# Routing a mixture of experts in tiles of 108 partitions by 3 tokens instead of 81 by 4

### Which function is being tuned?

```python
h = tok(x, ...)                                  # patches -> 49 tokens per image
h = concatenate([h, txt], axis=1)                # (32, 81, 128)
h = h + attn(layernorm(h), ...)
h = h + ffn(layernorm(h), ...)                   # out

def ffn(x, g1, g2, W1, b1, W2, b2):
    v1, i1 = top_k(xt @ g1, 2);                    w1 = softmax(v1)
    v2, i2 = top_k(einsum('td,gde->tge', xt, g2), 2); w2 = softmax(v2)
    c1, c2 = one_hot sums of i1 with w1, of i2 with w2
    hid = relu(einsum('td,gedh->tgeh', xt, W1) + b1)
    y = einsum('tgeh,gehd->tged', hid, W2) + b2
    return einsum('tgd,tg->td', einsum('tged,tge->tgd', y, c2), c1)
```

### What does the change do?

A routing tile is now 108 partitions by 3 tokens, the same 324 tokens. For that, `r` is written to DRAM in three parts (8, 8 and 16 images) at the start of routing and read back as `rr` in runs of three tokens. Sums and statistics run on `rr`. The blank fill moves from routing to the middle of attention (after the fifth of eight weight loads, in the same queue). The expert results are ordered by token and then by pick. The last stage loads them in eight transfers of 108 runs of 6 KB, without a ring, into the place of the first expert weights; VectorE does all additions, and two queues store. Semaphores of the first stage are cleared so that their numbers can be used again.

```diff
# attention
+                if c == CHUNKS // 2:
+                    sp.wait_ge(q["blank_ok"], 1)
+                    sp.dma_start(slots_dram.rearrange("(e p) f -> p e f", p=REGION)[0:PART],
+                                 blank[:, :].unsqueeze(1).to_broadcast([PART, GE + 1, SLOT])).then_inc(q["blank_out"], 16)
+            sp.wait_ge(q["blank_out"], 16)
...
+            pool.sem_clear(spent)
# route
-QUAD_STORES = 16 * QUAD * PICKS
+ROWS = 108
+COLS = QUAD * N // ROWS
+WIDE = COLS * QUADS
+QUAD_STORES = 16 * COLS * PICKS
...
-        rows = [sb(f"rows{k}", [N, QUAD, PICKS, SLOT]) for k in range(2)]
+        rows = [sb(f"rows{k}", [ROWS, COLS, PICKS, SLOT]) for k in range(2)]
...
-            sp.dma_start(slots_dram.rearrange("(e p) f -> p e f", p=REGION)[0:PART],
-                         blank[:, :].unsqueeze(1).to_broadcast([PART, GE + 1, SLOT])).then_inc(q["blank_out"], 16)
-            sp.wait_ge(q["blank_out"], 16)
+            h1_rows = h1_dram.rearrange("b n d -> (b n) d")
+            for n, (lo, hi) in enumerate(parts):
+                mine = slice(lo // COLS * QUAD, hi // COLS * QUAD)
+                sp.dma_start(h1_dram[mine].rearrange("b n d -> n b d"), r[:, mine, :]).then_inc(q[f"h1_out{n}"], 16)
...
+            for n, (lo, hi) in enumerate(parts):
+                sp.wait_ge(q[f"h1_out{n}"], 16)
+                for t in range(lo // COLS, hi // COLS):
+                    rows_t = h1_rows[QUAD * N * t:QUAD * N * t + QUAD * N, :]
+                    sp.dma_start(rr[:, COLS * t:COLS * t + COLS, :],
+                                 rows_t.rearrange("(p c) d -> p c d", c=COLS)).then_inc(q[f"rr_in{n}"], 16)
...
-                for b in range(QUAD):
+                for b in range(COLS):
                     for k in range(PICKS):
                         nc.gpsimd.indirect_dma_start(
                             out=slots_dram, out_offset=bass.IndirectOffsetOnAxis(ap=slot[u][:, k, b:b + 1], axis=0),
                             in_=rows[u][:, b, k, :], in_offset=None).then_inc(scattered[u], 16)
...
-            variances(dve, nc, r, st, mean, gap, rstd, q, parts[:2])
+            variances(dve, nc, rr, st, mean, gap, rstd, q, parts[:2], ["rr_in0", "rr_in1"], unroll=2 * COLS,
+                      arrivals=lambda n: 16 * (parts[n][1] - parts[n][0]) // COLS)
# combine
-        RING = 4
-        parts = [ctx.enter_context(nc.sbuf_tensor(f"parts{k}", [N, PICKS, QUAD, D], F32)) for k in range(RING)]
...
+        def load(eng, t):
+            rows = results_dram[QUAD * N * PICKS * t:QUAD * N * PICKS * (t + 1), :]
+            eng.dma_start(parts[0:ROWS, RUN * t:RUN * t + RUN],
+                          rows.rearrange("(p f) d -> p (f d)", p=ROWS)).then_inc(parts_in[t], 16)
...
+            for t in range(0, QUADS, 2):
+                load(sp, t)
+            for t in range(0, QUADS, 2):
+                store(sp, t)
...
         def _(dve):
...
             for t in range(QUADS):
-                add(pool, nc.gpsimd, t, t % RING, SHARE, QUAD, summed_pool)
+                dve.wait_ge(parts_in[t], 16)
+                at = rr[:, COLS * t:COLS * t + COLS, :]
+                for k in range(PICKS):
+                    if k > 0:
+                        dve.wait_ge(summed, PICKS * t + k)
+                    nc.vector.tensor_tensor(at, at, picks[:, COLS * t:COLS * t + COLS, k, :], ALU.add).then_inc(summed, 1)
```

More of the change, by code:

```diff
@@ L131, in patch_tokens @@
         stored = [sem(f"stored{k}") for k in range(2)]
+        numbers = range(borders_zero.num, stored[-1].num + 1)
         block = ctx.enter_context(nc.Block())
@@ L557, in _ @@
             add_bias(G - 1, 1)
+    return numbers
 HEADS, DK = 8, 16
@@ L569, with attention @@
 KPAD = 2 * N - 1
-def attention(nc, h_dram, txt, wide, wout_sb, b_cols, bout_row, mix, response, r, fetch_experts):
+def attention(nc, h_dram, txt, wide, wout_sb, b_cols, bout_row, mix, response, r, fetch_experts, slots_dram, spent):
     with ExitStack() as ctx:
@@ L609, in attention @@
         oT = [sb(f"oT{k}", [D, N]) for k in range(2)]
+        blank = sb("blank", [PART, SLOT])
         def banks(name, n=1):
@@ L745, in _ @@
         def _(pool):
+            pool.sem_clear(spent)
             nc.gpsimd.memset(ident[:, :], 0.0).then_inc(q["setup_pool"], 1)
+            nc.gpsimd.memset(blank[:, :], 0.0).then_inc(q["blank_base"], 1)
             nc.gpsimd.memset(mask[:, :], DK ** -0.5).then_inc(q["setup_pool"], 1)
@@ L769, in _ @@
             rstds(pool, nc, rstd, half, q, parts)
+            pool.wait_ge(q["blank_base"], 1)
+            nc.gpsimd.memset(blank[:, D:D + 1], SKIP).then_inc(q["blank_ok"], 1)
             def fetch(f, u, first):
@@ L1004, in _, with variances @@
             chunk(CHUNKS - 1, last=True)
-def variances(dve, nc, x, st, mean, gap, rstd, q, parts, loaded=(), done=0):
+def variances(dve, nc, x, st, mean, gap, rstd, q, parts, loaded=(), done=0, unroll=8, arrivals=lambda n: 32):
     for n, (lo, hi) in enumerate(parts, done):
         if loaded:
[L1016 to L1019, removed]
+            dve.wait_ge(q[loaded[n - done]], arrivals(n))
+        with dve.Fori(lo // unroll, hi // unroll) as j:
+            for u in range(unroll):
+                here = bass.ds(unroll * j + u, 1)
                 nc.vector.bn_stats(st[:, here, :].rearrange("p o s -> p (o s)"),
@@ L1073, with route @@
 ROUTE_STEPS = RESULT
-def route(nc, r, g1, g2, b2, slots_dram, tab_base, tab_expert, tab_skip):
+def route(nc, r, rr, h1_dram, g1, g2, b2, slots_dram, tab_base, tab_expert, tab_skip):
     with ExitStack() as ctx:
@@ L1095, in route @@
         b2_sb = sb("b2_sb", [GE, D])
[L1096 to L1103, removed]
-        rows = [sb(f"rows{k}", [N, QUAD, PICKS, SLOT]) for k in range(2)]
-        xT = [sb(f"xT_d{k}", [D, QUAD * N]) for k in range(2)]
@@ L1106, in route @@
[L1106 to L1136, removed]
+        st = sb("st_d", [ROWS, WIDE, 6])
@@ new lines, in route @@
+        mean = sb("mean_d", [ROWS, WIDE])
+        gap = sb("gap_d", [ROWS, WIDE])
+        rstd = sb("rstd_d", [ROWS, WIDE])
+        half = sb("half_d", [ROWS, WIDE])
+        shift = sb("shift", [ROWS, WIDE])
+        parts = ((0, 2 * COLS), (2 * COLS, 4 * COLS), (4 * COLS, WIDE))
+        xn = sb("xn_d", [ROWS, COLS, D])
+        rows = [sb(f"rows{k}", [ROWS, COLS, PICKS, SLOT]) for k in range(2)]
+        xT = [sb(f"xT_d{k}", [D, COLS * ROWS]) for k in range(2)]
+        place = sb("place", [ROWS, WIDE, PICKS])
@@ new lines, in route @@
+        order = sb("order", [ROWS, EXPERTS])
+        region = sb("region", [ROWS, GE])
+        before = sb("before", [ROWS, ROWS], BF16)
+        ones_b = sb("ones_b", [ROWS, ROWS], BF16)
+        ones_f = sb("ones_f", [ROWS, 1])
+        top = sb("top_d", [ROWS, 2, COLS, 9])
+        below = sb("below", [ROWS, COLS, 9, EXPERTS])
+        ranked = sb("ranked", [ROWS, COLS, 9, EXPERTS])
+        left = sb("left", [ROWS, COLS, 9, EXPERTS])
+        winner = sb("winner", [ROWS, 2, COLS, 9])
+        hot = sb("hot", [ROWS, 2, COLS, 9, EXPERTS])
@@ new lines, in route @@
+        margin = sb("margin", [ROWS, COLS, 9])
+        odds = sb("odds", [ROWS, COLS, 9])
+        part = sb("part", [ROWS, 2, COLS, 9])
+        either = sb("either", [ROWS, COLS, 9, EXPERTS])
+        chosen = sb("chosen", [ROWS, COLS, GE], BF16)
+        split = sb("split", [ROWS, 2, COLS, 9, EXPERTS])
+        share = sb("share", [ROWS, 2, 2, COLS, GROUPS])
+        gates = [sb(f"gates{k}", [ROWS, COLS, GE]) for k in range(2)]
+        gates_T = [sb(f"gates_T{k}", [GE, COLS * ROWS]) for k in range(2)]
@@ new lines, in route @@
+        slot_row = sb("slot_row", [ROWS, COLS, GE])
+        by_expert = sb("by_expert", [ROWS, 2, COLS, GE])
+        by_group = sb("by_group", [ROWS, 2, COLS, GROUPS])
+        picked = sb("picked", [ROWS, 2, 2, COLS, GROUPS])
+        slot_f = sb("slot_f", [ROWS, PICKS, COLS])
+        shares = sb("shares", [ROWS, PICKS, COLS])
+        slot = [sb(f"slot{k}", [ROWS, PICKS, COLS], I32) for k in range(2)]
+        added_f = sb("added_f", [ROWS, GE])
+        running = sb("running", [ROWS, GE], BF16)
@@ L1169, in _ @@
         def _(sp):
[L1170 to L1175, removed]
-            sp.dma_start(slots_dram.rearrange("(e p) f -> p e f", p=REGION)[0:PART],
-                         blank[:, :].unsqueeze(1).to_broadcast([PART, GE + 1, SLOT])).then_inc(q["blank_out"], 16)
-            sp.wait_ge(q["blank_out"], 16)
+            h1_rows = h1_dram.rearrange("b n d -> (b n) d")
+            for n, (lo, hi) in enumerate(parts):
+                mine = slice(lo // COLS * QUAD, hi // COLS * QUAD)
+                sp.dma_start(h1_dram[mine].rearrange("b n d -> n b d"), r[:, mine, :]).then_inc(q[f"h1_out{n}"], 16)
+                if n == 0:
+                    sp.dma_start(gate_w[:, 0:GROUPS], g1).then_inc(q["gates_in"], 16)
+                    sp.dma_start(gate_w[:, GROUPS:].rearrange("d (g e) -> d g e", g=GROUPS),
```

(125 more changed lines are left out.)

44 lines of the change are left out of this document (21 added, 23 removed).

### What did one profiled run look like?

The page is one execution under the profiler, slowest core; times in us unless marked ns, Lnnn a source line. Parts: engine busy times, 40 slices in busy tenths (PEclk is TensorE's granted clock), DMA queues, the critical chain, the costliest instruction groups (busy, mean ns, idle before and its releaser), DMA issues. The chain is left out here.

```text
span 736.6 us, 16667 instructions
## 1 busy us (share of the span) xinstructions
PE 438.9 (60%) x3468; PEld 376.2 (51%) x3469; DVE 459.0 (62%) x1445; ACT 280.4 (38%) x792; POOL 392.2 (53%) x464
## 2 busy tenths in 40 slices
PE   0119940699999998243332222108999999999200
PEld 0019940487878887232222212107888888888200
DVE  2257846767666775898665565105777777767266
ACT  0012310355555553242222211005777777767100
POOL 2033516322333332427777777753777777767455
PEclk9999985599999999555555555557999999999755
DMA  8930017444444410961111111112333333322066
GB/s 157 180 84 9 19 37 201 132 138 137 133 129 132 123 36 1 154 96 31 34 33 32 34 34 32 34 27 68 88 85 97 95 90 89 94 58 52 21 170 170
DMA packets 89548, 61.96 MB, mean 84 GB/s; under 512 B 23507, under 2 KB 82732, under 8 KB 89517
## 3 DMA queue, kind: packets, MB, share of 16 engines
q1 hardware_dynamic: 71257, 46.05, 26.6%
q0 software_dynamic: 11008, 11.15, 5.5%
q10 hardware_dynamic: 7252, 4.39, 2.7%
HBM read 44.25 MB, written 21.37 MB: 89 GB/s over the span
## 5 line engine op out<-in xcount | busy, mean ns | idle before, releaser
L1667 POOL DMA_INDIRECT expert_results<-y_e,place_e x144 | 140.0, 972 | 55.6 <-issue 35.7
L1226 POOL DMA_INDIRECT expert_slots<-rows,slot x128 | 126.5, 988 | 54.2 <-issue 38.4
L1715 PE MATMUL ps_ey<-w_sb,hidT_e 128*128 x576 | 98.9, 295 | 6.8 <-issue 2.4
L779 POOL TENSOR_TENSOR prob<-prob,top 81x648 f32<-81x648 f32 x32 | 40.5, 1266 | 107.7 <-DVE top L942 107.7
L1705 PE MATMUL ps_eh<-xT_e,w_now 128*128 128x128 f32 x576 | 95.8, 290 | 0.7 <-ACT w_now L1739 0.7
L1715 PEld LDWEIGHTS ps_ey<-w_sb,hidT_e 128*128 128x128 f32 x576 | 76.9, 194 | 15.7 <-issue 12.4
L1705 PEld LDWEIGHTS ps_eh<-xT_e,w_now 128*128 128x128 f32 x576 | 77.9, 196 | 4.9 <-ACT w_now L1739 1.2
L1761 DVE TENSOR_SCALAR b_now<-b_T 128x2 f32 x144 | 32.6, 227 | 57.0 <-ACT b_T L1723 32.7
L1739 ACT COPY w_now<-w_sb 128x256 f32 x144 | 58.3, 405 | 14.7 <-PE ps_eh L1705 12.0
L1770 DVE TENSOR_SCALAR hidT_e<-ps_eh,b_now 128x128 f32<-128x128 f32 x144 | 50.5, 351 | 11.3 <-PE ps_eh L1705 6.6
L1734 ACT COPY xT_e<-ps_ex 128x128 f32<-128x128 f32 x144 | 38.2, 265 | 38.5 <-PE ps_ex L1699 33.4
(11 more groups left out here) (231 smaller groups left out, 987.7 us busy)
## 6 DMA issues: line engine op xcount, KB each, us to landing
x_e<-expert_slots SPq DMA_DIRECT2D x144, 65.0 KB
w_sb<-in_L_ffn_W_dram SPq DMA_DIRECT2D x8, 1024.0 KB, 8.1
expert_slots<-blank SPq DMA_DIRECT2D x1, 4225.0 KB, 25.9
image<-in_x_dram SPq DMA_DIRECT2D x5, 756.0 KB, 27.3
hankel<-impulse_response SPq DMA_DIRECT2D x8, 410.1 KB
parts<-expert_results SPq DMA_DIRECT2D x16, 162.0 KB
parts<-expert_results ACTq DMA_DIRECT2D x16, 162.0 KB
expert_results<-y_e,place_e POOLq DMA_INDIRECT x144
```

The costliest lines, as they stand in the source:

```text
L779: nc.gpsimd.tensor_tensor(prob[u][:, :, :], prob[u][:, :, :], top[u][:, :].unsqueeze(2).to_broadcast([N, HEADS, N]), ALU.subtract).then_in ...
L1226: nc.gpsimd.indirect_dma_start(out=slots_dram, out_offset=bass.IndirectOffsetOnAxis(ap=slot[u][:, k, b:b + 1], axis=0), in_=rows[u][:, b, ...
L1667: nc.gpsimd.indirect_dma_start(out=results_dram, out_offset=bass.IndirectOffsetOnAxis(ap=place[u][:, 0:1], axis=0), in_=y[u][:, :], in_off ...
L1715: mm = pe.matmul(ps_y[v][:, 0:D], hidT[v][:, half, :], w2[:, D * half:D * half + D], start=(half == 0), stop=(half == 1))
```

### What were the times without the change?

| | before |
|---|---|
| time, median of 3 (lowest to highest) | 739.57 us (739.42 to 743.89) |
| the profiled execution: time, span | 738.39 us, 736.6 us |
| busy: PE, DVE, ACT, POOL | 438.9, 459.0, 280.4, 392.2 us |
| issue of the blank fill, and of the routing scatters (first, last) | 298.4, and 325.6, 489.9 us |
| start of the first and the second routing step on DVE | 307.13, 321.13 us |
| first load issue of the last stage | 696.07 us |
| DMA packets, bytes | 89548, 61.96 MB |

### What did the forecast say?

The prediction took routing to be bound by GpSimd issuing scatters. Its terms, -41 for scatters, +4.5 for routing's start, +3 for attention and -11 for the last stage, summed to -44.5, so 695 us, range 686 to 709.

### Faster or slower?

Faster: a run takes 5.5% less time than it did.

| | before | after |
|---|---|---|
| time, median (lowest to highest) of 5 | 739.57 us (736.48 to 743.89) | 701.83 us (692.61 to 702.08) |
| ratio to before, 95% interval | | 0.9453 (0.9411 to 0.9495) |
| the profiled execution: time, span | 738.39, 736.6 us | 692.61, 690.8 us |
| first VectorE instruction of routing | 296.6 us | 299.0 us |
| first and last scatter of routing | 325.6, 489.9 us | 329.8, 452.5 us |

The kernel became 5.5% faster, by 37.7 us in the medians.

What follows compares the result with a forecast made beforehand.

Steps and rivals of the forecast that it cites:

- The forecast of 41 us: Routing's scatters on GpSimd: 96 instead of 128 issues, priced per instruction whatever the rows, take 32 x 1.29 = 41 us away.
- VectorE able to deliver a tile in 15.4 us: Routing: VectorE must deliver a tile within 12 x 1.29 = 15.4 us; estimated 12.5 us, so GpSimd still sets the pace.
- minus 11 us: Last stage: larger runs land all tiles early; 32 additions plus first load and last store make 29 us instead of 41.
- plus 4.5 us: Start of routing: rows go to DRAM and back, 8 us each way, but the fill leaves; first scatter near 330.
- attention's 3 us: Attention: the blank fill queues among its loads and may delay one Hankel load, plus 3 us.
- The rival of the prediction: Routing's scatters: issue time grows with rows from 81 to 108, the 41 us stay, 748 us; chance of slower 0.02.

### Why the prediction came out as it did

The main cause of the gain is the smaller number of scatters. GpSimd issued 96 instead of 128, back to back, at 0.99 us and a gap of 0.30, whatever the rows (988 ns with 81 rows, 986 with 108), and the scatter phase fell from 165.6 to 123.7 us. With four more issues of 16 rows for each tile the phase went from 122.7 back to 161.2 us between the first and the last scatter, and the kernel from 700.2 to 733.9 (its handover to the experts was 6.5 us shorter). An issue of 16 rows took 869 ns. The forecast of 41 us, with the price on the issue and VectorE able to deliver a tile in 15.4 us, was right in mechanism and size: VectorE's free step took 11.9 us, where 12.5 had been estimated.

The last stage was forecast at minus 11 us and gave 13.4 (40.53 to 27.13). The mechanism was as put: all loads start at once, and 32 additions set the end, at 0.56 us each. Taken over alone by the kernel before, with runs of 2 KB and 512 elements to an addition, the new stage gave 6.6 us. Beside GpSimd an addition of 384 elements had taken 0.70 us, and without it 0.56. The Trainium skill, in "GPSIMD Engine Reference", section 8, Key points, says that GpSimd shares its SBUF interfaces with VectorE and contends with VectorE's instructions that have two SBUF inputs. These numbers agree, though no run took GpSimd's share away and left the rest as it was.

The start of routing was forecast at plus 4.5 us and was plus 1.8 (29.3 to 31.1): the way of the rows out to DRAM and back took about the place of the fill.

The step that failed is attention's 3 us. The prediction gave the blank fill, moved among attention's loads, 3 us for one delayed Hankel load (the matrix that ScalarE copies into the one that TensorE uses for the next sixteen channels, a chunk). The delay itself was sized well: in three executions with the fill in the middle of attention the chunk with the late load took 3.3, 3.5 and 4.4 us longer than before. What the term left out is TensorE's clock behind the wait. Where TensorE was idle for 3.2 us, its granted clock then fell from 1.00 to a mean of 0.55 over 10 us, the same matmuls took 1.35 us instead of 0.71, and the next chunk took 5.9 us longer. After 4.05 idle us the next chunk took 2.9 us longer, after 1.67 none. So the two chunks around the fill took 41.1, 47.4 and 45.2 us, against 37.9 before: 3.2, 9.5 and 7.2 us more. With the fill issued behind the last weight load they took 37.9 again, and nothing waited for that load. That kernel took 0.940 of the time of the kernel before, and the change 0.942 and 0.945, with intervals that overlap, so this gain is shown in the stage and not in the whole time. With the fill put back into routing instead, routing's start took 41.5 us instead of 30.8, and the kernel 703.4 us beside 700.2, again with intervals that overlap: no gain of the move is shown, as of the 10.7 us that it freed in routing it cost 3.2 to 9.5 in attention. In the execution with 41.1 us the fill was issued at 195.1 us and landed at 228.1, and the Hankel load behind it released ScalarE at 231.7. That order agrees with the Trainium skill, "DMA: Bandwidth & Descriptors", section "Queues, rings and completion order": a queue's descriptors are consumed in ring order on each DMA engine.

The sum also left out the handover from routing to the experts, which grew from 4.2 to 9.7 us. Four kernels with 96 scatters have GpSimd's 9.8 us there, one with the extra scatters 3.3; writing the loop out changed nothing. The DMA engines moved nothing in most of that time, so it is not the scatters' writes. Its cause is not settled.

So the 695 us forecast met a median of 701.8 inside the range of 686 to 709, and a profiled execution of 692.6. In that execution the scatters came as forecast and the misses cancelled, which was luck: start and last stage were 5 us better together, the handover was 5.5 us worse, and attention, with the short stall, ended 2.4 us later where 3 had been put. The other four executions took 8.2 to 9.5 us longer, and no profile shows where. A second profiled execution of the same kernel (704.7 us) took as long from routing on, within 0.2 us, and 11.9 us longer up to there: 6.3 us in the two chunks around the fill, by the lower clock, and 4.9 us by a clock that rose late, ahead of the fill, which no step of the prediction had. That the four lost their time in the same way is likely but not shown.

The rival of the prediction, an issue that grows with its rows, would have left 748 us; an issue of 108 rows took 986 ns, no more than one of 81.

### What carries over to other kernels?

Where GpSimd's indirect DMAs set the pace, count the issues and fill their partitions: 96 of 108 rows did the work of 128 of 81 rows and took three quarters of the time. A bulk transfer that is moved out of one stage goes into the queue of another. Look for a load with a deadline behind it, and issue it behind the last of these. Price a stall of TensorE with the clock that it may lose, not with the wait alone.

### What did the runs show of the hardware?

- An indirect DMA cost GpSimd nearly the same for 16 to 128 rows: 869 ns for 16, 988 for 81, 986 for 108, 972 for 128, and a gap of 0.30 us.
- Behind a wait of TensorE for a late load the clock fell in two of three executions. After 3.2 idle us it was 0.50 from 240 to 252 us; after 4.05 idle us it was 0.50 from 240 to 243 us and back at 1.00 from 246 on; after 1.67 idle us it stayed at 1.00. In that third execution it had been at 0.50 for about 4 us ahead of the wait, with TensorE busy.
- In attention TensorE's clock rose to 1.00 some 10 us later in some executions. From 144 to 154 us it was 0.95 to 1.00 in four of eight profiled executions (the kernel before, that with the new last stage alone, that with the fill back in routing, the first of the change) and 0.50 to 0.59 in the other four, all with the fill in attention. From the first Toeplitz copy to the second it took 29.0 to 29.6 us in the former and 33.1 to 34.0 in the latter. Whether this has to do with the change is open, as the rise comes ahead of the fill and the first execution of the change did not have it.
